# Three elementwise operations moved between engines in a fused adaLN, attention and six-layer local-attention kernel on 8 cores

**Profiler page.** One profiled execution on the slowest core, in us unless ns is written; L12 is line 12 of the kernel. 1 busy time (PEld: TensorE's weight loads), 2 busy tenths in 40 slices (PEclk: granted clock), 3 DMA queues, 4 the chain that ended last, 5 costly groups with the idle time before them and its releaser, 6 DMA issues. The chain is left out here.

```text
span 694.5 us, 15918 instructions; the slowest of 8 cores (687.9 to 694.5 us)
## 1 busy us (share of the span) xinstructions
PE 612.3 (88%) x5727; PEld 352.5 (51%) x5727; DVE 496.6 (72%) x962; ACT 446.4 (64%) x894; POOL 406.5 (59%) x437
## 2 busy tenths in 40 slices
PE   2827999999989987589988899999999999999984
PEld 1402333333332323256665567776676677767674
DVE  4547877777773765688766787788787787888862
ACT  3601676776654665347776667777787777787870
POOL 4700001222020032699895999998998988998850
PEclk9955999999995999899999999999999999999996
DMA  6643234334542230274333453464363454542210
GB/s 126 143 127 106 79 87 100 90 96 131 160 141 77 77 96 21 56 209 113 84 78 111 137 122 79 113 196 100 98 178 90 106 166 130 119 97 76 71 40 11
DMA packets 56613, 73.55 MB, mean 106 GB/s; under 512 B 11604, under 2 KB 37208, under 8 KB 55756
## 3 DMA queue, kind: packets, MB, share of 16 engines
q1 hardware_dynamic: 55184, 71.67, 39.5%
q10 hardware_dynamic: 840, 0.84, 0.5%
q0 software_dynamic: 512, 0.02, 0.0%
HBM read 54.80 MB, written 17.56 MB: 104 GB/s over the span
## 5 line engine op out<-in xcount | busy, mean ns | idle before, releaser
L1806 ACT ACTIVATE probs<-exp_ps 128x448 f32<-128x448 f32 x256 | 127.4, 543 | 96.9 <-PE exp_ps L1742 55.7
L1818 DVE TENSOR_REDUCE maxima<-max_ps 128x1 f32<-128x1024 f32 x112 | 134.3, 1215 | 62.6 <-PE max_ps L1710 36.4
L989 POOL TENSOR_TENSOR rn<-ss,minus_half 128x8 f32<-128x8 f32 x78 | 129.7, 1663 | 6.5
L1905 POOL DMA_DIRECT2D qst<-mrow x16 | 8.6, 539 | 183.3 <-DVE mrow L1839 183.3
L996 POOL TENSOR_TENSOR t<-t 128x512 f32<-128x512 f32 x78 | 99.1, 1273 | 27.9 <-DVE t L815 27.5
L1740 PE MATMUL exp_ps<-qst,kst 85*128 85x448 bf16 x256 | 80.6, 370 | 4.5 <-DMA qst<-mrow 3.5
L441 PE MATMUL proj_ps<-wqkv,xs 128*128 128x512 f32 x156 | 81.5, 606 | 2.5 <-DVE t L815 1.7
L812 DVE TENSOR_TENSOR t<-proj_ps,rot 128x512 f32<-128x512 f32 x78 | 53.7, 689 | 23.0 <-ACT sq L660 22.4
L1755 PE MATMUL acc_ps<-probs,vst 128*9 128x448 f32 x512 | 63.1, 566 | 5.0 <-ACT probs L1806 4.8
L1702 PE MATMUL max_ps<-kmx,qmx 32*128 32x512 bf16 (+1 forms) x256 | 47.8, 423 | 15.8 <-DMA band<-lines 12.2
L696 ACT ACTIVATE kT<-turn_ps 64x512 f32<-64x512 f32 x80 | 47.3, 591 | 17.4 <-PE turn_ps L458 16.1
(11 more groups left out here) (209 smaller groups left out, 1176.0 us busy)
## 6 DMA issues: line engine op xcount, KB each, us to landing
vw<-v_rows SPq DMA_DIRECT2D x38, 512.0 KB, 6.7
v_rows<-vals SPq DMA_DIRECT2D x40, 256.0 KB, 2.1
wqkv<-in_L_ffn_Wqkv SPq DMA_DIRECT2D x6, 1536.0 KB, 8.6
band<-lines SPq DMA_DIRECT2D x16, 288.0 KB
kst<-k_rows SPq DMA_DIRECT2D x16, 288.0 KB
ctx_rows<-y SPq DMA_DIRECT2D x14, 224.0 KB
wo_l<-in_L_ffn_Wo SPq DMA_DIRECT2D x6, 512.0 KB, 10.2
k_rows<-parts_k SPq DMA_DIRECT2D x8, 256.0 KB
```

The lines of the kernel that those rows point to most:

```text
L989: pool.tensor_tensor(rn[:, c, :], ss[:, c, :], minus_half[:, 0:HC], ALU.pow)\
L1806: act.activation(probs[step % PROBS][:, :], exp_ps[:, step % RING, 0:FRAME], ACT.Exp)\
L1818: dve.tensor_reduce(maxima[:, h % 2, qt, half:half + 1], max_ps[j % 2][:, :, :], AX.XY, ALU.max)\
```

**Old kernel.**

- median of 3 runs: 698.25 us (698.0 to 702.43)
- the profiled execution: 696.29 us; span of its slowest core 694.5 us
- spans of the 8 cores: 687.9 to 694.5 us
- busy, share of the span: PE 88%, PEld 51%, DVE 72%, ACT 64%, POOL 59%
- granted TensorE clock from 400 to 680 us: 1.00
- 400 to 680 us, busy: PE 267.94, PEld 194.56, DVE 219.15, ACT 213.72, POOL 248.49 us of 280

**Reference program.**

```python
def local_attention(q, k, v):          # windows of 32 queries, 64 keys: the window and the 32 keys before it
    ...
    sim = jnp.einsum('bhwie,bhwje->bhwij', bq, bk2) * QK_SCALE
    sim = jnp.where(mask, -jnp.finfo(sim.dtype).max, sim)
    attn = jax.nn.softmax(sim, -1)
    out = jnp.einsum('bhwij,bhwje->bhwie', attn, bv2)
...
def ffn_layer(x, g, bln, W1, b1, W2, b2):
    mu = x.mean(-1, keepdims=True)
    var = ((x - mu) ** 2).mean(-1, keepdims=True)
    xn = (x - mu) / jnp.sqrt(var + 1e-05) * g + bln
    hg = xn @ W1 + b1
    a, gate = jnp.split(hg, 2, -1)
    return a * jax.nn.gelu(gate, approximate=False) @ W2 + b2
for i in range(DEPTH):                 # DEPTH = 6
    x = attn_layer(shift_tokens(x), Wqkv[i], q_scale[i], k_scale[i], Wo[i]) + x
    x = ffn_layer(shift_tokens(x), ln_g[i], ln_b[i], W1[i], b1[i], W2[i], b2[i]) + x
```

**Change tried.** Three operations change their engine and their place in its list. The subtraction of the maximum moves from GpSimd to VectorE, right behind the maximum of the same half. The scale and shift of the feedforward norm move from VectorE to ScalarE, and the copy of the last 32 keys moves from VectorE (start of the step) to ScalarE; both stand there at the end of the step, ahead of `exp(n, 1)`.

```diff
+            def carry_k(n):                       # in scalar
...
+                for c in range(QC, QK):
+                    after(act, C["turn_copied"][c], n - 1)
+                act.activation(kT[n % 2][:, :, :, 0:WINDOW], kT[1 - n % 2][:, :, :, P:P + WINDOW], ACT.Copy)\
+                   .then_inc(S["k_carried"], 1)
...
+            def scale_and_shift(n):
...
+                act.wait_ge(ffn_weights[layer % 2], loaded(layer, FFN_DMAS))
+                after(act, S["xhat_ready"], m)
+                act.activation(xn[:, :], xn[:, :], ACT.Identity, scale=lnc[layer % 2][:, 0:1],
+                               bias=lnc[layer % 2][:, 1:2]).then_inc(S["xn_ready"], 1)
...
                 copy_probs(n, 0)
                 copy_v(n + 1, 1)
+                carry_k(n + 1)
+                scale_and_shift(n - 1)
                 exp(n, 1)
...
-            def carry_k(n):                       # in vector
...
-                dve.tensor_copy(kT[n % 2][:, :, :, 0:WINDOW], kT[1 - n % 2][:, :, :, P:P + WINDOW])\
-                   .then_inc(S["k_carried"], 1)
...
+            def shift_scores(n, j):
...
+                after(dve, H["max_ready"][j], att[n])
+                dve.tensor_tensor(sm[:, r, :], sm[:, r, :], mx[:, r].unsqueeze(2).to_broadcast([P, HC, KEYS]),
+                                   ALU.subtract).then_inc(H["scores_shifted"][j], 1)
...
                 dve.tensor_tensor(xn[:, :], dev[:, :], rstd_ps, ALU.mult).then_inc(S["xhat_ready"], 1)
-                after(dve, S["xhat_ready"], m)
-                dve.tensor_scalar(xn[:, :], xn[:, :], lnc[layer % 2][:, 0:1], lnc[layer % 2][:, 1:2], ALU.mult, ALU.add)\
-                   .then_inc(S["xn_ready"], 1)
...
                 add_squares(n, 0)
-                carry_k(n)
                 add_rest(n)
...
                 maxima(n, 0)
+                shift_scores(n, 0)
                 deviations(n - 1)
...
                 maxima(n, 1)
+                shift_scores(n, 1)
                 modulate_rest(n)
...
-            def shift_scores(n, j):               # in gpsimd
...
             for n in steps:
-                shift_scores(n, 0)
                 invert_rest(n)
                 add_rotated(n + 1, 2)
                 add_rotated(n + 1, 0)
                 inverse_std(n - 1)
-                shift_scores(n, 1)
                 prepare_tables(n)
```

More of the change, by code:

```diff
@@ L697, in copy_k @@
                 last.then_inc(C["turn_copied"][c], 1)
+            def carry_k(n):
+                if not 0 <= n < N:
+                    return
+                if n - 2 in att:
+                    for used in H["scores_ready"]:
+                        after(act, used, att[n - 2])
+                for c in range(QC, QK):
+                    after(act, C["turn_copied"][c], n - 1)
+                act.activation(kT[n % 2][:, :, :, 0:WINDOW], kT[1 - n % 2][:, :, :, P:P + WINDOW], ACT.Copy)\
+                   .then_inc(S["k_carried"], 1)
             def exp(n, j):
@@ L742, in square_dev @@
                 act.activation(dev2[:, :], dev[:, :], ACT.Square).then_inc(S["dev_squared"], 1)
+            def scale_and_shift(n):
+                m = att.get(n)
+                if m is None:
+                    return
+                layer = units[n][0]
+                act.wait_ge(ffn_weights[layer % 2], loaded(layer, FFN_DMAS))
+                after(act, S["xhat_ready"], m)
+                act.activation(xn[:, :], xn[:, :], ACT.Identity, scale=lnc[layer % 2][:, 0:1],
+                               bias=lnc[layer % 2][:, 1:2]).then_inc(S["xn_ready"], 1)
             def gelu(n):
@@ L816, in rotate @@
                                   by_half.to_broadcast([P, HC, 2, half]), ALU.mult).then_inc(C["rot_ready"][c], 1)
-            def carry_k(n):
[L820 to L826, removed]
-                dve.tensor_copy(kT[n % 2][:, :, :, 0:WINDOW], kT[1 - n % 2][:, :, :, P:P + WINDOW])\
-                   .then_inc(S["k_carried"], 1)
             def scale_scores(n, j):
@@ L847, in maxima @@
                 dve.tensor_reduce(mx[:, r], sm[:, r, :], AX.X, ALU.max).then_inc(H["max_ready"][j], 1)
+            def shift_scores(n, j):
+                if n not in att:
+                    return
+                r = slice(HC * j, HC * j + HC)
+                after(dve, H["max_ready"][j], att[n])
+                dve.tensor_tensor(sm[:, r, :], sm[:, r, :], mx[:, r].unsqueeze(2).to_broadcast([P, HC, KEYS]),
+                                   ALU.subtract).then_inc(H["scores_shifted"][j], 1)
             def denominators(n, j):
@@ L896, in normalise @@
                     return
-                layer = units[n][0]
-                dve.wait_ge(ffn_weights[layer % 2], loaded(layer, FFN_DMAS))
                 after(dve, S["rstd_spread"], m)
@@ L1008, in normalise_k @@
                     .then_inc(k_normed[c - QC], 1)
-            def shift_scores(n, j):
[L1011 to L1016, removed]
             def inverse_std(n):
```

**Predicted.** The prediction took TensorE, working through its list in order, as the pacing engine (268 of 280 us busy). 15.2 us lost less 5.5 us regained is 9.7 us, giving 708.0 us, range 698 to 715 us.

**Outcome.** Run time went up by 1.3%.

The changed kernel takes 707.79 us (median of 4 runs, 706.96 to 714.71), against 698.57 us before in the same comparison: ratio 1.0131, 95% interval 1.0067 to 1.0194, so it is slower by 9.2 us.

The account below looks back on a forecast made before the run.

Parts of the forecast that it names:

- The two operations ahead of the exp delay TensorE in every step: Key copy, scale and shift on ScalarE before the exp of half 1: some 0.8 us in each of 19 steps, 15.2 us lost.
- The sizes of the two operations: On ScalarE, key copy taken as 0.60 us like another 128x512 copy, scale and shift as 0.31 us like another 128x128 operation.
- The freeing of GpSimd gives 5.5 us back: Without two subtractions of 1.04 us a step, five late table places, about 1.1 us each with tails, may return 5.5 us.
- GpSimd is late only where it prepares tables: GpSimd delays TensorE only at five table places in the stack; at one the turn of the keys waited 1.02 us.
- The work moved to VectorE is nearly free: Subtractions of 0.69 us per half on VectorE: first in idle time, second delays the norm's product about 0.4 us.
- ScalarE's list comes last anyway: The norm's product's delay of about 0.4 us on VectorE is less than what ScalarE puts ahead of it.
- TensorE absorbs the later exp: Strongest opposite case: queued work on TensorE covers the later exp while GpSimd's relief stays, 698.25 - 5.5 = 692.8 us.

**Why the prediction was right in its direction and size, and where its steps failed.**

The prediction said 708.0 us, with a range of 698 to 715 us; 707.79 us were measured. Its steps:

**The two operations ahead of the exp delay TensorE in every step: right, and the main cause.** It expected the exp of the second half of the heads to begin as soon as ScalarE's value copy ended, so that a key copy and a scale and shift put between them would arrive at TensorE in full, there being no slack: 0.8 us in each of 19 steps, 15.2 us. In the trace TensorE waits 0.87 us for that exp in nearly every step and 16.2 us in all, against 1.1 us before: 15.1 us more. This is why the changed kernel is slower. Cause and size are shown by a run that kept the change but put those two operations behind the exp on the same engine: 693.09 us instead of 707.79 us, 14.7 us less, and the wait back to 0.9 us. With only the copy ahead of the exp the wait was 9.4 us and the time 701.81 us.

**The sizes of the two operations.** It took 0.60 us for the copy and 0.31 us for the scale and shift, the latter from a Square of the same 128x128 shape. They took 0.62 us and 0.48 us. The sum hardly moved, since an operation starts about 0.1 us before the one ahead of it on ScalarE has ended: from start to start they cost 0.52 + 0.39 = 0.91 us, beside the 0.9 us that the prediction used. The Square's row was still the wrong stand-in, as it has no scale and bias columns. On this the Trainium skill, page "ScalarE: Activation LUTs", section "What ACT_TABLE_LOAD costs", says that an activation with immediate operands takes 186 ns plus 0.833 ns for each element of the row, that each scale or bias given as a column adds about 93 ns, and that activations back to back overlap by about 93 ns. An estimate by that page is 186 + 107 + 2 x 93 = 479 ns for the scale and shift, and 613 ns for the copy; this trace has about 482 and 622 ns and an overlap of about 0.1 us, so it agrees.

**The freeing of GpSimd gives 5.5 us back: the step that failed.** The prediction added this as a term of its own: without the two subtractions of 1.04 us GpSimd would no longer be late with the normalised keys once a layer. The wait did go, from 8.1 to 1.5 us. But the changed kernel did not need the freeing for it. With copy, scale and shift moved to ScalarE and the subtraction left on GpSimd, the wait fell to 2.2 us all the same: a TensorE that idles 0.87 us for the exp comes 0.87 us later to the keys, and the late GpSimd is hidden behind that. A step with tables took 20.6 us before and 20.5 us there. If the terms added, that kernel would have taken about 713 us (698.2 + 15.2); it took 709.01 us. Moving the subtraction on top made 709.01 us into 707.79 us, with intervals that overlap, so no gain is resolved.

Moved alone on the kernel before, the subtraction did shorten the kernel: 694.73 us against 698.21 us, 3.5 us by the medians and 0.33% by the measured ratio (0.13% to 0.53%), where 5.5 us would be 0.8%. So the two terms do not add. Over 17 steps the subtraction alone saved 4.0 us (329.5 to 325.5) and the other two operations alone cost 8.5 us (to 338.0); together they cost 7.7 us (337.2), not 4.5 us.

The total came out all the same, because either change ends the same wait and the prediction subtracted it once. It had the right amount of waiting under a wrong name, so the close agreement of 708.0 us with 707.79 us is partly luck and says nothing for this step. Its claim that GpSimd is late only where it prepares tables was also not quite so: the ten waits there sum to 5.9 us, and two waits elsewhere, of 1.34 and 0.85 us, make up the rest of the 8.1 us.

**The work moved to VectorE is nearly free: right, with the delay taken too large.** The prediction put the norm's product 0.4 us later and held that ScalarE's list comes last anyway. The product moved by 0.09 us against the values' matmuls (from 0.16 to 0.25 us behind their start). VectorE had been idle for 0.26 us ahead of the product before and is not now, which fits the small shift. With the subtraction alone moved to it the kernel became faster, which rules out VectorE's load as the cause.

**TensorE absorbs the later exp: did not happen.** The prediction named this as the way to 692.8 us. The modelled ends of matmuls were no hidden slack here: an exp 0.91 us later made 0.87 us of idle time.

**What to carry to other kernels.**

Before an operation is moved to an engine with idle time, find what stands behind it in that engine's list: here ScalarE was about 64% busy, and 0.9 us put ahead of the one exp that TensorE waits for cost 15 us of waiting, while the same 0.9 us behind that exp cost nothing (693.09 us against 707.79 us, and 0.85% below the kernel before). Two waits of one engine that works in order need not be two terms: here the longer first wait already hid most of the second, so a gain and a loss on different waits have to be read in one sequence, step by step.

**What the runs showed that was not expected.**

A relief of 2.08 us a step on GpSimd, the engine that was 248 of 280 us busy before, was worth only 0.33% by itself by the measured ratio (3.5 us by the two medians), as GpSimd kept TensorE waiting mainly in the five steps with tables: there the step fell from 20.6 to 19.9 us, while the others stayed at 19.2 to 19.4 us. On top of the longer steps no gain from it was resolved.
